# Order of SiLU, rounding and the down projection in the last turns of an attention and FFN layer

**Trace summary.** How to read it: one execution, slowest core, us unless ns; L and a number is a source line. 1 busy time by engine, 2 the same in 40 slices (tenths; PEclk the granted TensorE clock), 3 DMA queues, 4 the chain that set the end, 5 groups by cost and what they waited for, 6 DMA issues and landing times.

```text
span 487.0 us, 11245 instructions
## 1 busy us (share of the span) xinstructions
PE 479.5 (98%) x4291; PEld 367.4 (75%) x4291; DVE 415.2 (85%) x939; ACT 257.9 (53%) x444; POOL 89.7 (18%) x98
## 2 busy tenths in 40 slices
PE   8999999999999999999999999999999999999995
PEld 5786877868778687877868778687877868868765
DVE  5778968879799797988979889797988979799896
ACT  4776435565455555545555455544545554365553
POOL 1322110402103030210402103030210402115012
PEclk9999999999999999999999999999999999999999
DMA  8425066284744837467283754737467281561212
GB/s 311 167 86 174 3 220 213 90 284 147 260 171 173 262 105 256 150 237 237 90 303 122 254 179 171 261 107 259 150 236 237 86 301 46 186 205 46 86 57 76
DMA packets 67657, 85.30 MB, mean 175 GB/s; under 512 B 4016, under 2 KB 47024, under 8 KB 67632
## 3 DMA queue, kind: packets, MB, share of 16 engines
q1 hardware_dynamic: 67344, 84.70, 50.0%
q10 hardware_dynamic: 288, 0.26, 0.2%
HBM read 48.24 MB, written 36.18 MB: 173 GB/s over the span
## 4 chain that ended last, share of the span: by engine, by line
PE 77%; DVE 11%; DMA 5%; issue 2%; ACT 2%; POOL 1%; SPq 0%; POOLq 0%; DVEq 0%; ACTq 0%
PE up_ps L1088 28%; PE abcd_ps L1088 22%; PE gate_ps L1088 21%; PE abcd_ps L1140 3%; DVE h L646 3%; PE gate_ps L1118 2%; DVE st L715 2%; DMA wd_raw<-x_way 2%; DVE h_lo L636 1%; DMA x_way<-wu_raw 1%; ACT h_hi L427 1%; DVE r L732 1%; DMA wkv_raw<-att_way 1%; DVE r L767 1%; DMA wqp_raw<-w_q 1%
## 5 line engine op out<-in xcount | busy, mean ns | idle before, releaser
L427 ACT ACTIVATE h_hi<-h 128x512 fp32r<-128x512 f32 (+1 forms) x97 | 60.6, 626 | 72.9 <-DVE h L646 72.2
L341 POOL TENSOR_TENSOR rstd<-ve,minus_half 128x4 f32<-128x4 f32 (+2 forms) x36 | 35.5, 985 | 332.0 <-DVE ve L727 330.8
L636 DVE TENSOR_TENSOR h_lo<-h,h_hi 128x512 fp32r<-128x512 f32 (+1 forms) x97 | 63.3, 679 | 25.6 <-ACT h_hi L427 25.3
L432 ACT ACTIVATE silu<-gate_ps 128x512 f32<-128x512 f32 x95 | 55.8, 587 | 48.0 <-PE gate_ps L1088 47.9
L646 DVE SCALAR_TENSOR_TENSOR h<-up_ps,silu 128x512 f32<-128x512 f32 x95 | 65.1, 685 | 17.3 <-ACT silu L432 17.2
L1088 PE MATMUL gate_ps<-x1T_lo,wg_hi 128*128 128x512 f32 x192 | 71.2, 438 | 0.6 <-ACT silu L432 0.6
L1088 PE MATMUL up_ps<-x1T_lo,wu_hi 128*128 128x512 f32 x192 | 62.5, 393 | 0.0
L1088 PE MATMUL gate_ps<-x1T_top,wg_top 128*128 128x512 f16 x192 | 57.6, 382 | 0.0
L1088 PE MATMUL up_ps<-x1T_top,wu_top 128*128 128x512 f16 x192 | 57.1, 379 | 0.1
L424 ACT ACTIVATE kv<-abcd_ps 128x512 f32<-128x512 f32 x55 | 32.7, 597 | 40.7 <-PE abcd_ps L1088 40.7
L364 POOL TENSOR_TENSOR xb<-x_raw,bias_sb 128x1024 f32<-128x1024 f32 x16 | 38.7, 2418 | 50.6 <-DVE den L669 48.4
(11 more groups left out here) (194 smaller groups left out, 1003.4 us busy)
## 6 DMA issues: line engine op xcount, KB each, us to landing
x_raw<-x_tok SPq DMA_DIRECT2D x16, 512.0 KB, 3.7
att_way<-wg_raw SPq DMA_DIRECT2D x30, 256.0 KB, 3.5
wkv_raw<-att_way SPq DMA_DIRECT2D x30, 256.0 KB, 3.0
xT_raw<-x_chan SPq DMA_DIRECT2D x14, 512.0 KB, 4.5
x_way<-wu_raw SPq DMA_DIRECT2D x28, 256.0 KB, 2.4
wd_raw<-x_way SPq DMA_DIRECT2D x28, 256.0 KB, 3.0
out<-out_sb SPq DMA_DIRECT2D x14, 512.0 KB, 3.4
x_keep<-r SPq DMA_DIRECT2D x12, 512.0 KB, 2.6
```

The source lines that it names most:

```text
L341: nc.gpsimd.tensor_tensor(rs[:, tiles], ve[:, tiles], minus_half[:, tiles], ALU.pow).then_inc(rs_ok, 1)
L427: nc.scalar.activation(dst, src, ACT.Copy).then_inc(ok, 1)
L432: nc.scalar.activation(silu[:, j % 2, :], gate_ps[bank_of(j)][:], ACT.Silu, scale=WSCALE).then_inc(silu_ok[j], 1)
L636: return nc.vector.tensor_tensor(lo, raw, f32(hi), ALU.subtract)
```

**Old kernel.**

| | before |
|---|---|
| median of 3 runs | 489.92 us (489.38 to 491.33) |
| the profiled execution | 488.87 us, span 487.0 us |
| PE busy | 479.5 us, 98% of the span |
| DVE busy | 415.2 us, 85% |
| ACT busy | 257.9 us, 53% |
| granted TensorE clock | 0.998 |

**Computes.**

```python
def attn(x, qkv_weight, proj_weight, proj_bias):
    qkv = relu(einsum('bnc,oc->bno', x, qkv_weight)).reshape(B, N, 3, H, D)
    q, k, v = qkv[:, :, 0], qkv[:, :, 1], qkv[:, :, 2]
    v_pad = concatenate([v, ones], axis=-1)
    vk = einsum('bnhe,bnhd->bhed', v_pad, k)
    vk_q = einsum('bhed,bnhd->bnhe', vk, q)
    proj_input = (vk_q[..., :D] / (vk_q[..., D:] + EPS)).reshape(B, N, C)
    return einsum('bnc,oc->bno', proj_input, proj_weight) + proj_bias

def ffn(x, wg, wu, wd):          # int weights times 1/127
    h = silu(einsum('bsd,hd->bsh', x, wg)) * einsum('bsd,hd->bsh', x, wu)
    return einsum('bsh,dh->bsd', h, wd)

x = layernorm(x + attn(x, ...))
x = layernorm(x + ffn(x, ...))
```

**Modification.** In turns 14 and 15 ScalarE does SiLU of block j+1 ahead of the rounding of h of block j. In turn 14 the two halves of attT are rounded one behind h_hi of block 0 and one behind h_hi of block 1 (before: both ahead of h_hi of block 1), and VectorE's attT_lo is split in the same way, with h of block 3 ahead of the block transposes of att. The down projection of batch 14 goes over all four token tiles for blocks 0 and 1 and then for each further block (before: three tiles for blocks 0 to 3, then 4, then 5, and the fourth tile by itself at the end); both waits for r1 stand ahead of it.

```diff
--- before.py
+++ after.py
@@ -462,9 +462,9 @@
             def x1T_top_of(count):
                 T_hi_of(count - 1, x1T_mm, x1T_top, x1T_top_ok, x1T_ps)
 
-            def attT_hi_spread(b):
+            def attT_hi_spread(b, halves=range(KC)):
                 act.wait_ge(proj_mm[1], b)
-                for k in range(KC):
+                for k in halves:
                     act.wait_ge(attT_in[k], 16 * b)
                     rounded(by_token(attT_hi, k), spread(attT_raw, k), attT_hi_ok[k])
 
@@ -576,11 +576,13 @@
                 attention_step(i)
 
             def step_before_last(i):
+                silu_of(i - 1, 0)
                 for j in range(NH):
-                    silu_of(i - 1, j)
-                    if j == 1:
-                        attT_hi_spread(i)
+                    if j < NH - 1:
+                        silu_of(i - 1, j + 1)
                     h_hi_of(i - 1, j)
+                    if j < KC:
+                        attT_hi_spread(i, (j,))
                 attT_hi_spread(i + 1)
                 act.wait_ge(stored, 16 * (i - 2))
                 out_tiles(NB - 3, out_sb, r2, rstd2, range(NT)).then_inc(out_ok, 1)
@@ -982,10 +986,11 @@
             stats_2(i - 1)
             h_of(i - 1, 1)
             variance_2(i - 2)
-            attT_lo_spread(i)
+            attT_lo_spread(i, (0,))
             h_of(i - 1, 2)
+            attT_lo_spread(i, (1,))
+            h_of(i - 1, 3)
             att_blocks(i + 1)
-            h_of(i - 1, 3)
             h_lo_of(i - 1, 0, 1)
             h_of(i - 1, 4)
             h_lo_of(i - 1, 2, 3)
@@ -1399,13 +1404,12 @@
             gate_up(i - 1, *range(NH))
 
             pe.wait_ge(r1_ok[0], i + 1)
-            for blocks in (range(4), (4,), (5,)):
-                for t in range(3):
+            pe.wait_ge(r1_ok[1], i + 1)
+            for blocks in ((0, 1), (2,), (3,), (4,), (5,)):
+                for t in range(NT):
                     last = down_part(i - 1, t, blocks, last_down[t])
-                    if NH - 1 in blocks and t == 1:
-                        last.then_inc(down_mm[0], 1)
-            pe.wait_ge(r1_ok[1], i + 1)
-            down_part(i - 1, 3, range(NH), last_down[3]).then_inc(down_mm[1], 1)
+                    if NH - 1 in blocks and t % 2:
+                        last.then_inc(down_mm[t // 2], 1)
 
             gate_up(i, *range(NH))
             for t in range(2):
```

**Effect.** Change in run time: -0.29%.

| | before | after |
|---|---|---|
| median of 7 runs | 489.92 us (489.38 to 491.33) | 488.59 us (487.91 to 489.02) |
| ratio | | 0.9971, 95% interval 0.9957 to 0.9985 |
| the profiled execution | 488.87 us, span 487.0 us | 489.02 us, span 487.2 us |

A forecast was written before the change was run, and what follows sets the result against it. It took TensorE to pace the last turns, its few waits coming from VectorE, fed by ScalarE. Closed gaps of 0.62 plus 0.58 to 0.85 us, about 1.3 us, gave 488.6 us, range 487.7 to 489.7.

The forecast's parts named there:

- The term for turn 14: Gate and up of batch 13: SiLU ahead and split attT close VectorE's two gaps of 0.31 us, gaining 0.62 us.
- TensorE would get only what VectorE gives: Batch 13: TensorE regains its 0.60 us wait but then waits for x1 from dense VectorE, which gains only 0.62 us.
- The term for turn 15: Down of batch 14: earlier SiLU and the order by blocks let 48 matmuls run without waits, 0.58 to 0.85 us less.
- The slow case: Second half of attT landing 3 us later stalls TensorE in block 5: about 492.5 us; slower had chance 0.04.

**Why the forecast of the time was right, and one of its terms was not.**

The forecast was 488.6 us with a range of 487.7 to 489.7, built of 0.62 us in turn 14 and 0.58 to 0.85 us in turn 15, against 489.92 before. The time was 488.59 us (ratio 0.9971, 0.9957 to 0.9985, that is 0.7 to 2.1 us less).

**The main cause of the measured outcome** is where SiLU of the next block stands on ScalarE. In turn 14 SiLU of block 2 stood behind two things: the rounding of the second half of attT, for whose transfer ScalarE waited 0.95 us, and the rounding of h of block 1; VectorE's h of block 2, and through it the end of the stretch, waited for that SiLU. The forecast had this wait for the transfer, and the chain of the kernel before runs through it. In the changed kernel no transfer and no work of ScalarE stands in the chain from VectorE's h of block 0 to that of block 5, and VectorE sets the end of the stretch: from its h of block 0 of batch 13 to the first gate matmul of batch 14 it took 22.04 us before and 21.00 after. With the part in turn 14 alone it took 21.02 us, and that kernel's time was 0.9976 of before (0.9964 to 0.9988). With ScalarE's old order put back in turn 14 and the rest of the change kept, the stretch took 22.95 us and the time was 1.0010 of before (0.9998 to 1.0022), so SiLU ahead is needed. With SiLU ahead and attT rounded and subtracted whole, as before, the time was 0.9956 of before (0.9940 to 0.9973), at least 1.3 us less, of which turn 15 can be 0.7. So SiLU ahead gives, by an estimate from these four runs and the traces, 0.6 us or more in turn 14 without the split. In turn 15 the stretch from the first gate matmul of batch 14 to that of batch 15 fell from 17.23 to 16.50 us.

Together the traces give 1.04 + 0.73, about 1.8 us, with turn 14 counted from VectorE's h of block 0; counted from the first gate matmul of batch 13 turn 14 gives 0.72 us (24.99 to 24.27) and the sum is 1.45 us, since that h came 2.95 us behind the matmul in the one execution and 3.27 in the other. The interval of the time holds both sums and the forecast of 1.3 us alike, so the close hit of the median does not confirm the terms.

**The term for turn 14 was mis-sized: 0.62 us forecast, 1.0 us measured from VectorE's h of block 0.** The forecast added up the two idle times of 0.31 us that the profile shows on VectorE. Two things were missing. A wait costs more than its row says: VectorE's instructions of 128x512 last 0.68 to 0.69 us but start every 0.60 us when none waits, and around the two waits the starts lay 0.99 and 1.00 us apart, so each cost 0.39 to 0.40. That makes 0.79 us. Most of the rest, 0.22 us, shows no idle time at all. ScalarE and VectorE went round in a ring: h, its rounding, SiLU of the next block, and the next h. In the kernel with SiLU ahead in turn 15 alone, whose turn 14 is that of before, ScalarE's and VectorE's rows are:

```profile
435.19 0.63 ACT L427 ACTIVATE h_hi<-h 128x512 fp32r<-128x512 f32 x1 [0.76 <-DVE h L648]
435.73 0.58 ACT L432 ACTIVATE silu<-gate_ps 128x512 f32<-128x512 f32 x1
...
434.47 0.69 DVE L648 SCALAR_TENSOR_TENSOR h<-up_ps,silu 128x512 f32<-128x512 f32 x1
...
436.34 0.69 DVE L648 SCALAR_TENSOR_TENSOR h<-up_ps,silu 128x512 f32<-128x512 f32 x1
436.95 1.28 DVE L638 TENSOR_TENSOR h_lo<-h,h_hi 128x512 fp32r<-128x512 f32 x2
438.22 0.69 DVE L648 SCALAR_TENSOR_TENSOR h<-up_ps,silu 128x512 f32<-128x512 f32 x1
```

The rounding starts 0.72 us behind h, SiLU ends 1.12 us behind that (435.73 + 0.58), and h follows 0.03 us later: a round of 1.87 us. VectorE's own three instructions of a block need 1.80 us, as the changed kernel shows, where SiLU is done early:

```profile
435.73 0.68 DVE L650 SCALAR_TENSOR_TENSOR h<-up_ps,silu 128x512 f32<-128x512 f32 x1
436.33 1.28 DVE L640 TENSOR_TENSOR h_lo<-h,h_hi 128x512 fp32r<-128x512 f32 x2
437.53 0.68 DVE L650 SCALAR_TENSOR_TENSOR h<-up_ps,silu 128x512 f32<-128x512 f32 x1
```

So VectorE looked full while ScalarE paced it, at 0.07 us a round. From h of block 2 to h of block 5 the kernel before took 5.62 us (430.93 to 436.55) and three rounds at 1.80 us are 5.40.

**That TensorE would get only what VectorE gives was right.** The forecast said that gate and up gain more than arrives, since TensorE then waits for x1. (Of gate and up it said that TensorE waits 0.60 us before the fourth block; it is the fifth, block 4, whose banks SiLU and h of block 2 free.) Gate and up of batch 13 went from 11.92 us (423.00 to 434.92) to 10.86 us (424.69 to 435.55), 1.06 us, of which 0.72 us was left at the first gate matmul of batch 14, and in the changed kernel VectorE's instructions make up the chain behind them. With about 0.8 us of VectorE's work left out (h_lo of two blocks for a quarter of the tokens) the stretch shortened by 0.81 us, and the chain up to the last matmul then was TensorE alone; that kernel took 486.60 us, 0.9938 of before (0.9918 to 0.9958). The Trainium skill, page Perfetto Trace Analysis, section Optimization Strategy, says to "find the gaps between slices on that engine" and the semaphore behind each. The two gaps of this case were found so, and the trace agrees with it for them; the 0.22 us of the ring were no gap, and came out only from the distance between starts.

**The term for turn 15 was right in size, 0.73 us in a forecast of 0.58 to 0.85, with slips in its sum and an incomplete reason.** The forecast took the down of batch 14 as 6.63 us, from a start in the timeline (458.75) to an end in the chain (465.38), which counts 0.16 us later; in the timeline alone it took 6.47 us (458.75 to 465.22). And 48 matmuls without a wait take 5.74 us and not 6.05, since waits hid in the pace of 0.126 us. The slips pull opposite ways: by 6.47 and 6.05 the low end would have been 0.42 us; that 0.73 us lies in the range is partly luck.

The forecast gave the two edits of this part one gain between them: h sooner by SiLU, and the lead of the new order of the down. With SiLU ahead in turn 15 alone the stretch was 16.52 us; with the down by blocks alone, and VectorE idling 1.19 us as before, 16.50 us; with both 16.50. Either was enough, and the second added nothing to it. The wait was for h_lo of blocks 2 and 3 at the start of the down, in the kernel before:

```profile
459.10 0.28 PE L1088 MATMUL abcd_ps<-wd_hi,h_lo 128*128 128x256 f32 x1
459.50 0.38 PE L1088 MATMUL abcd_ps<-wd_hi,h_hi 128*128 128x256 f32 x1
459.72 0.28 PE L1088 MATMUL abcd_ps<-wd_hi,h_lo 128*128 128x256 f32 x1
460.10 0.39 PE L1088 MATMUL abcd_ps<-wd_hi,h_hi 128*128 128x256 f32 x1
```

The matmuls of blocks 2 and 3 start 0.40 and 0.38 us behind the one ahead, where 0.12 us is the pace; block 3 starts 0.63 us later than six matmuls at that pace behind 458.75. With SiLU ahead h_lo of blocks 2 and 3 comes 0.72 us sooner, 10.05 us behind the first gate matmul of batch 14 (448.96 to 459.01) where it was 10.77 (447.99 to 458.76). That covers it, and so does 1.9 us of other work put in front. With the down by blocks alone one matmul pair of batch 15 loses 0.2 us, since its weight load waits 0.37 us for VectorE's h, which is later there.

**The slow case that the forecast named, a late second half of attT, did not come.** In the changed kernel ScalarE rounded that half with no wait for it. With SiLU ahead kept and attT unsplit, ScalarE did not wait between the two halves either; VectorE waited 0.72 us there for the first half, as its rounding stood behind SiLU of block 2, which waited for TensorE. No run had the transfer land 3 us later, so the 492.5 us of that case stay untested.

**What stays open.** The times alone resolve neither half of the turn 15 part: 0.9991 (0.9977 to 1.0004) and 0.9996 (0.9984 to 1.0007); that each gives 0.7 us rests on the traces. What the split is worth stays open: without it the time was 0.9956 of before (0.9940 to 0.9973), not above the changed kernel's, and from the first gate matmul of batch 13 to the end it took 62.4 us against 62.5 us of the changed kernel, while from VectorE's h of block 0 the stretch was 0.83 us longer (21.83 us against 21.00). In that profile x1T came back early, VectorE's h of block 0 started only 2.51 us behind the first gate matmul, and the chain ran through TensorE's gate of block 2, so that the measure from VectorE's h counts some time that VectorE spent waiting for TensorE. It rests on four runs and one profile. Open too is why the kernel with less work on VectorE took 1.6 us less than the changed kernel by the ratios where its stretch was 0.81 us shorter.

**What to carry to other kernels.**

Where two engines hand a tile back and forth, compare the distance between the starts of the same instruction with the sum of the engine's own work per round: a ring that is 0.07 us slower than that shows no idle time, and the engine looks full. Put the instruction that the other engine waits for ahead of those that only follow it or that wait for a transfer, here SiLU of the next block ahead of the roundings. Before making two edits against one wait, see whether either covers it alone. And before comparing a stretch between two executions, see in the chain of each whether the stretch begins on it: an engine that starts early only to wait makes its stretch longer and the kernel no slower.

**What the runs showed of the hardware.**

A wait of VectorE costs more than the idle time of its row: 0.31 us in the row were 0.39 to 0.40 us in the distance of starts, since the following instruction otherwise begins 0.08 us before the end of the one ahead (0.68 us long, starts 0.60 us apart). Rows of x1T_lo in the kernel after (duration ns min/median/max, first and last start):

```profile
L643 DVE TENSOR_TENSOR x1T_lo<-wd_raw,x1T_top x2: 691/692/692, 423.0 to 423.7; 128x512 fp32r<-128x512 f32 x2
```

The Trainium skill, page VectorE: DVE Perf Modes, in its section on the TRN2 errata, has (N+151)/0.96 ns for a tensor_tensor add in fp32, 691 ns at N = 512. The trace agrees with 691 to 692 ns for these subtractions. In a row without waits the starts lie closer than that: attT_lo, h, attT_lo and h of the kernel after start at 430.93, 431.54, 432.14 and 432.74 us, 0.60 us apart.

The same transfer of turn 13, wd_raw from x_way, 256 KB from DRAM, landed 3.6 to 3.7 us after its issue in the profile of before, 4.6 to 4.7 with the part in turn 14 alone, and 2.7 to 4.9 us over all eight profiles, with the same code around it. That scatter is of the size of the whole effect studied here. It did not reach the end in every kernel: in the profile with less work on VectorE, where it took 4.2 us, the chain was TensorE alone.
